# Cross-attention and routed expert layer on one core: V in two column tiles without its bias, context loaded once, first LayerNorm one batch a step

**Profile.** The page is one execution under the profiler, slowest core; times in us unless marked ns, Lnnn a source line. Parts: engine busy times, 40 slices in busy tenths (PEclk is TensorE's granted clock), DMA queues, the critical chain, the costliest instruction groups (busy, mean ns, idle before and its releaser), DMA issues.

```text
span 196.9 us, 4014 instructions
## 1 busy us (share of the span) xinstructions
PE 156.7 (80%) x1158; PEld 115.0 (58%) x1158; DVE 129.1 (66%) x370; ACT 106.8 (54%) x261; POOL 104.4 (53%) x186
## 2 busy tenths in 40 slices
...
GB/s 178 272 182 163 286 224 0 53 87 25 30 85 53 207 53 166 68 177 110 137 150 128 202 186 124 218 185 155 232 144 195 198 102 156 175 131 96 135 150 27
DMA packets 24645, 27.78 MB, mean 141 GB/s; under 512 B 3376, under 2 KB 20016, under 8 KB 24624
## 3 DMA queue, kind: packets, MB, share of 16 engines
...
HBM read 13.10 MB, written 2.10 MB: 77 GB/s over the span
## 4 chain that ended last, share of the span: by engine, by line
PE 44%; POOL 21%; DVE 12%; DMA 8%; issue 7%; ACT 5%; SPq 2%; POOLq 0%; ACTq 0%; DVEq 0%
PE bank_g L698 10%; POOL xn L344 5%; PE bank_g L639 5%; POOL rstd L323 5%; PE bank_g L595 5%; DMA ew<-in_experts 4%; PE bank_c L670 4%; DMA x_sb<-in_x 3%; DVE v_all L782 3%; PE bank_d L670 3%; POOL k_diag L350 3%; PE bank_e L626 2%; PE bank_q L649 2%; POOL rstd L338 2%; PE bank_a L575 2%
## 5 line engine op out<-in xcount | busy, mean ns | idle before, releaser
L698 PE MATMUL bank_g<-ew,hid_t 128*128 128x128 f32 x256 | 32.4, 280 | 2.0 <-ACT hid_t L495 1.5
L698 PEld LDWEIGHTS bank_g<-ew,hid_t 128*128 128x128 f32 x256 | 29.9, 191 | 6.2 <-issue 5.3
L878 DVE RECIPROCAL inv_sum<-denom 128x256 f32<-128x256 f32 x16 | 27.8, 1736 | 0.5 <-DMA denom<-heads_sb 0.5
L439 ACT ACTIVATE xn<-x_sb,shift,rstd 128x128 f32<-128x128 f32 x28 | 12.3, 486 | 26.7 <-POOL shift L330 26.7
L344 POOL TENSOR_SCALAR xn<-x,mv,rstd 128x128 f32<-128x128 f32 x32 | 25.3, 800 | 1.7
L335 POOL TENSOR_TENSOR ve<-mv,eps_sb 128x2 f32<-128x2 f32 x16 | 3.1, 195 | 42.2 <-DVE mv L848 42.2
L799 DVE TENSOR_TENSOR y_sb<-bank_g,x_b 128x256 f32<-128x256 f32 x16 | 6.8, 425 | 24.7 <-PE bank_g L698 24.6
L595 PE MATMUL bank_g<-probs_t,v_all 128*32 128x256 f32 x256 | 20.6, 447 | 0.3 <-DVE y_sb L799 0.3
L495 ACT ACTIVATE hid_t<-bank_c,ew 128x256 f32<-128x256 f32 x32 | 13.4, 472 | 11.6 <-PE bank_c L670 11.6
L320 POOL TENSOR_TENSOR ve<-mv,eps_sb 128x2 f32<-128x2 f32 x16 | 3.1, 195 | 29.4 <-DVE mv L861 29.4
L670 PE MATMUL bank_c<-xn_t,ew 128*128 128x256 f32 x64 | 18.4, 415 | 0.0
...
## 6 DMA issues: line engine op xcount, KB each, us to landing
q_stack<-q_parts SPq DMA_DIRECT2D x48, 128.0 KB, 2.2
...
denom<-heads_sb SPq DMA_DIRECT2D x16, 128.0 KB, 2.1
numer<-heads_sb SPq DMA_DIRECT2D x16, 128.0 KB, 2.1
out_y<-y_sb SPq DMA_DIRECT2D x16, 128.0 KB, 2.0
x_sb<-in_x SPq DMA_DIRECT2D x2, 768.0 KB, 5.4
...
```

Of the source, the lines that this page charges most:

```text
L439: nc.scalar.activation(xn1[:, n, q, :], x_sb[:, n, q, :], ACT.Identity, bias=shift1[:, n, q, :], scale=rstd1[:, n, q, :]).then_inc(xn1_act, 1)
L698: mm = nc.tensor.matmul(bank_g[:, 0, q * P:(q + 1) * P], hid_t[:, c, q * P:(q + 1) * P], w2_of(par, c), start=(c == 0 and q == 0), stop=(c ...
L878: nc.vector.reciprocal(inv_sum[:], denom[:]).then_inc(inv_done, 1)
```

**Timings so far.**

- median of 3 runs: 198.39 us (197.11 to 200.12)
- the profiled execution's own time: 198.65 us
- its span in the profile: 196.9 us
- busy in the span: TensorE, VectorE, ScalarE, GpSimd: 156.7, 129.1, 106.8, 104.4 us
- read from HBM, written to it: 13.10 MB, 2.10 MB

**Reference program.**

```python
def layernorm(x, eps=1e-5):
    return (x - mean(x)) / sqrt(var(x) + eps)

# 16 heads of 8 features; x is (16, 256, 128), ctx is (16, 64, 128)
Q = layernorm(x) @ Wq.T + bq
K = ctx @ Wk.T + bk
V = ctx @ Wv.T + bv
attn = softmax(Q K^T / sqrt(8)) V          # per head
x = x + attn @ Wo.T + bo
xn = layernorm(x)
e = argmax(xn.mean(tokens) @ Wr + br)      # one of 8 experts per batch
out = x + relu(xn @ W1[e] + b1[e]) @ W2[e] + b2[e]
```

**Patch.**

- V is projected in two halves of eight batches (steps 0 and 1) into bank_g. Each batch takes two products with 64 columns, one into partitions 0 to 63 and one into 64 to 127, as two column tiles. The keys are no longer doubled: the context is loaded once, with 64 columns a batch, and the weights' columns are sorted so that each tile holds the heads that its partitions need.
- V's bias is not added to V. Since the weights of a softmax sum to one, it passes through to the output as a constant row: project_bv multiplies it with Wo in step -1, and VectorE's add_bias_rows adds it to bo (bo_all), which add_bo uses.
- v_all is filled by fill_v on GpSimd with zeros and ones ahead (steps -1 and 0), and V is copied into it by four plain copies of 64 partitions and 512 elements: two on VectorE in step 0, two on ScalarE in step 1.
- K's second and third piece are projected into bank_g in steps -1 and 0, ahead of V.
- The first LayerNorm has three tables, and mostly one batch a step: the statistics run to step 10, the scalings to step 11, normalise_x to step 12. From step 4 on normalise_x takes a batch that was scaled a step before.
- On GpSimd normalise_heads stands ahead of add_bo, and the diag_k of the second and third group of K stand in steps 1 and 2. x is loaded in five pieces instead of four. The second context load is issued ahead of the second half of the constants.

```diff
-        XLOADS = [0, 1, 4, 10, B]
-        KPIECES = [(0, 4, flat(bank_g)), (4, 12, flat(bank_c)), (12, B, flat(bank_d))]
-        AHEAD = {-3: (0,), -2: (1,), -1: (2, 3), 1: (4, 5), 2: (6, 7), 3: (8, 9), 4: (10, 11), 5: (12, 13), 6: (14, 15)}
+        XLOADS = [0, 1, 2, 4, 10, B]
+        KPIECES = [(0, 4), (4, 12), (12, B)]
+        STATS_AT = {-3: (0,), -2: (1,), -1: (2,), 0: (3, 4), 1: (5,), 2: (6, 7), **{t: (t + 5,) for t in range(3, B - 5)}}
+        SCALE_AT = {-3: ((0, 1),), -2: ((1, 2),), -1: ((2, 3),), 0: ((3, 4),), 1: ((4, 5),), 2: ((5, 7),),
+                    **{t: ((t + 4, t + 5),) for t in range(3, B - 4)}}
+        XN_AT = {0: (2,), 1: (3,), 2: (4,), 3: (5, 6), **{t: (t + 3,) for t in range(4, B - 3)}}
...
+            def fill_v(half):
+                mine = v_all[:, 8 * half:8 * (half + 1)].rearrange("p b c r k -> p (b c) (r k)")
+                nc.gpsimd.tensor_copy(mine, const("v_fill").unsqueeze(1).to_broadcast([P, 8 * PAIRS, 32])
+                                      ).then_inc(vfill_done, 1)
...
                 if live(t - 3):
+                    normalise_heads(t - 3)
                     add_bo(t - 3)
-                    normalise_heads(t - 3)
...
-                for n in AHEAD.get(t, ()):
-                    scale1(n)
-                if t == 2:
+                for a, b in SCALE_AT.get(t, ()):
+                    scale1(a, b)
+                if t == -1:
+                    pool.wait_ge(cst_in[0], 16)
+                    fill_v(0)
+                if t == 0:
+                    diag_k(0, 0)
+                    fill_v(1)
+                if t == 1:
                     diag_k(1, 0)
                     diag_k(1, 1)
-                if t == 5:
+                if t == 2:
                     diag_k(2, 0)
-                if t == 6:
                     diag_k(2, 1)
...
+            def v_of(half, h):
+                act.wait_ge(v_proj, half + 1)
+                act.wait_ge(vfill_done, half + 1)
+                rows = slice(HALF * h, HALF * (h + 1))
+                mine = v_all[rows, 8 * half:8 * (half + 1)].rearrange("p b c r k -> p (b c) r k")
+                nc.scalar.copy(mine[:, :, HD * h:HD * (h + 1), 0],
+                               flat(bank_g)[rows].rearrange("p (c d) -> p c d", d=HD)).then_inc(v_act, 1)
...
+            def project_v(half):
+                if half == 0:
+                    pe.wait_ge(klo_done, len(KPIECES))
+                else:
+                    pe.wait_ge(v_dve, 2)
+                for k in range(8):
+                    for h in range(2):
+                        mm = nc.tensor.matmul(flat(bank_g)[HALF * h:HALF * (h + 1), k * HALF:(k + 1) * HALF],
+                                              ctx_sb[:, 8 * half + k, :], const("wv_t")[:, HALF * h:HALF * (h + 1)],
+                                              start=True, stop=True, tile_position=(0, HALF * h))
                 mm.then_inc(v_proj, 1)
+
+            def project_bv():
+                pe.wait_ge(cst_in[1], 16)
+                nc.tensor.matmul(bank_f[:, 0, 0:P], const("bv_rep"), const("wo_t"), start=True, stop=True
+                                 ).then_inc(bv_proj, 1)
...
-                if n == 1:
-                    pe.wait_ge(klo_done, 3)
-                if n == 2:
-                    pe.wait_ge(v_ready, 2 * 4)
-                if n == 3:
-                    pe.wait_ge(v_ready, 4 * 4)
...
+                if t == -1:
+                    dve.wait_ge(cst_in[1], 16)
+                    low_k(1)
+                    add_bias_rows()
                 if t == 0:
-                    low_k(1)
                     low_k(2)
-                if t == 1:
-                    dve.wait_ge(cst_in[1], 16)
-                    v_of(0)
-                    v_of(1)
+                    v_of(0, 0)
+                    v_of(0, 1)
+                if t == 2:
                     place_k(1)
-                if t == 2:
-                    v_of(2)
-                    v_of(3)
```

More of the change, by code:

```diff
@@ L137, in xattn_moe_kernel @@
         cst_in = [sem(f"cst_in{k}") for k in range(2)]
-        ctx_in = [sem(f"ctx_in{k}") for k in range(3)]
+        ctx_in = [sem(f"ctx_in{k}") for k in range(2)]
         kstack_in = [sem(f"kstack_in{k}") for k in range(2)]
@@ L507, in _ @@
                     high_q(t + 1)
+                if t == -1:
+                    high_k(1)
                 if live(t):
@@ L521, in _ @@
                 if t == 1:
+                    v_of(1, 0)
+                    v_of(1, 1)
+                if t == 2:
                     place_k(1)
-                if t == 3:
+                if t == 4:
                     place_k(2)
-                for n in AHEAD.get(t, ()):
-                    if n >= ON_DVE:
-                        normalise_x(n)
+                for n in XN_AT.get(t, ()):
+                    normalise_x(n)
+                if live(t + 2) and t >= 0:
+                    xn1_transposed(t + 2)
                 if live(t - 3):
@@ L731, in _ @@
                     project_k(0)
+                if t == 0:
+                    project_k(2)
                 if live(t):
```

157 lines of the change are left out of this document (71 added, 86 removed).

**Effect.** Faster: a run takes 7.1% less time than it did.

The changed kernel took 184.28 us (median of 4, 182.29 to 185.41), beside 197.9 us for the kernel before on the same chip: a ratio of 0.929, with a 95% interval from 0.918 to 0.940. That is faster, by 13.6 us. The forecast was 186.7 with a range from 182 to 193. The profiled execution took 184.64 with a span of 183.1.

What follows compares the result with a forecast made beforehand. Steps before 8 were taken as bound by V copies, a ring of waits and a low clock, later steps by TensorE. Step 8 starting at 89.1 instead of 101.01 gives 198.65 - 11.9, said as 186.7 us, range 182 to 193.

Steps and rivals of the forecast that it cites:

- three signs of being wrong: Wrong if step 1 loses more than 5 us, the ring stays at 10.9, or steps 8 to 11 exceed 8.2.
- the ring: In steps 4 to 7, loop of waits from project_o over GpSimd, transpose2, scores and logits: 10.92 us, forecast 10.0.
- Start and step 0: Context lands at 9.0, transposed maxima start at 15.95; step 1 starts at 20.7 us, before 19.91.
- V: Each V half, 32 passes of 64 columns in two column tiles, taken as 2.2 us, between 1.8 and 3.7.
- Step 1: scores_t(0) waits for k_diag on GpSimd until 24.8; step 2 starts at 32.3 instead of 30.04, 2.3 us lost.
- Steps 2 and 3: Step 2 takes 8.1 us; project_o(0) comes at 45.65 in step 3; step 4 starts at 51.55 instead of 56.71.
- Steps 4 and 5: Wait of 0.88 at the logits goes; step 5 starts at 61.55, step 6 at 73.4 instead of 80.28.
- rival B: Clock rises sooner, step 5's dense part taking 4.3 us instead of 7.75: about 183.3 in all; chance 0.17.
- Steps 6 and 7: No wait longer than TensorE's own work is left: 7.84 us each, step 8 at 89.1 instead of 101.01.
- rival D: Slower than before: clock stays near 1.2 GHz through the middle, 4.9 us per such step, 201.5; chance 0.03.
- Steps 8 to 11: One added scaling, statistics and normalise_x a step, costed at nothing as covered by slack; uncovered, up to 5.4 us in all.
- rival C: Added scalings not covered on GpSimd: 5.4 us given back, 192.1; chance 0.13 with several short unseen waits (189 to 194).

Runs made afterwards that it cites:

- the tiles in turn: Changed kernel with all V passes of one column tile issued before the other's; one run, V halves 2.94 and 3.31 us instead of 1.97 and 1.98.
- The early k_diag: Changed kernel with k_diag(0,0) moved ahead of fill_v in step -1 on GpSimd: 183.44 us, ratio 0.929 to the kernel before.
- all three edits: Changed kernel with k_diag(0,0) early, K's third k_diag group in steps 7 and 8, and 14 unread TensorE products in steps 2 to 4: 177.16 us, ratio 0.894.
- the last kernel: The kernel with all three edits plus four more unread TensorE products ahead of transpose1 in step 1: 177.13 us, ratio 0.885.
- The kernel before with one batch a step: Kernel before with only the changed kernel's first LayerNorm tables and order (normalise_heads ahead of add_bo), V as before: 190.66 us, ratio 0.967.
- The kernel with pairs: Changed kernel with the first LayerNorm's old table, two batches a step, and ScalarE's old order: 188.92 us, ratio 0.957.
- The waits filled: Changed kernel with 14 more TensorE products, results unread, in the waits of steps 2 to 4: 181.09 us, ratio 0.917.
- the lengthened scaling: Changed kernel with two more pow on GpSimd behind each scaling in steps 6 to 11; one run, steps 8.86 us long from step 8 on.

**Why the prediction was right, point by point.**

**The sum.** Forecast 11.9 us up to step 8, measured 14.3. The error of 2.4 adds up from the steps (measured less forecast): start -0.51, step 0 -0.25, step 1 +0.35, step 2 -0.74, step 3 +0.47, step 4 -0.12, step 5 -1.59, steps 6 and 7 -0.02. The 0.5 more behind step 8 gives a fifth of it back. None of the three signs of being wrong came: step 1 lost 1.8, the ring is 9.88, and steps 8 to 11 take 7.84 to 7.86.

**Start and step 0.** "I take 9.0" for the landing of the context was too late. By the row above it took 5.5 from an issue at about 1.2, so it landed near 6.7, and project_k(1) started at 8.69, held by project_q alone. The transposed maxima stood at 15.48 instead of 15.95. The load's rate fell from 83 to 70 KB per us (768 KB in 9.2, 384 in 5.5), but its time fell too, and nothing on the path waited for it. So the rule of the Trainium skill, "DMA: Bandwidth & Descriptors", section Specifications, on transfers under 512 B agrees with this trace only as to the rate; that by it "the halved load would save nothing" was my step, and the 3.7 us saved show it wrong.

**V.** 2.2 a half was taken, 1.97 measured, and the tiles in turn show why the value lies near the lower bound of 1.8: the two tiles overlap, though not wholly. The copies took 1.41 and 1.30 where 1.3 and 1.16 stood.

**Step 1.** The wait for k_diag came where it was placed, at 24.52 against 24.8, and the loss by the end of step 1 was 1.8 against 2.3. That 24.52 is so close is partly luck: the V products ended 0.8 sooner than forecast (19.39 against 20.2), and from there to scores_t it took 5.1 instead of 4.6. The early k_diag shows that the wait was real, and also that without it VectorE's maxima hold the second half of scores_t until 23.91 instead of the 25.08 of the kernel after.

**Steps 2 and 3.** Step 2 took 7.36 and not 8.1. Its terms came from steps at a granted clock of 0.61 to 0.66; here it was 0.77, with all three edits it was 7.76 at 0.69, and in the last kernel 6.39 at 1.00; that points to the clock, and no run changes the clock alone. Step 3's project_o(0) came at 45.47 against 45.65, behind k_diag and attn_t as written. Counted from the start of step 2, GpSimd's chain to it took 13.58 where 13.3 stood, and TensorE, ready sooner, only waited longer: so most of the 0.74 saved in step 2 came back as step 3's 0.47.

**Steps 4 and 5.** The ring of 10.0 was 9.88, and ScalarE's wait for shift, 26.7 us in before, is gone from the profile. The first part of step 5, from its scores to project_o, took 3.76 where 4.15 stood. The step of the prediction that was mis-sized is "step 5 runs ... from there to step 6's scores in 7.75, as before": from project_o at 64.51 to the next scores at 71.01 it took 6.50. The two part rows of step 5 in the windows show why: the granted clock was 0.50 to 65.50, the 1.2 GHz level, and 1.00 from 66.70 on, the 2.4 GHz level, and TensorE had not waited since 60.13. In before it waited 0.88 at the logits of the same step and was without a wait only from 71.05, 1.5 before project_o; now that stretch begins 4.4 before it. So rival B came true in part: 1.25 of the 3.45 that it would have brought. That the removed 0.88 is what let the clock rise sooner is argued, not shown. The kernel before with one batch a step speaks for it: it has no wait at these logits and went from project_o (69.27) to the next scores (75.22) in 5.95. The kernel with pairs speaks against it, since its step 5 kept a wait of 0.88 (9.97 less 9.09 busy) and was granted 0.86, with 5.57 for the same stretch (65.09 to 70.66). The waits filled show only that work in the waits raises the clock. What made it rise sooner in after stays open.

**Steps 6 and 7** took 7.83 and 7.85 where 7.84 was forecast, and rival D with its slow steps did not come.

**Steps 8 to 11.** The scalings were hidden, but by less than I thought. GpSimd's wait for mv, which the earlier trace rows gave with 9.1 us in three steps, is in the same steps of the kernel after:

```profile
POOL ve L347 <- DVE mv L873: 5.2, 3, 1.8
```

That reads like 1.7 us to spare a step; the lengthened scaling shows 0.30. By that, one pow more on GpSimd (0.69) would have made rival C's ring the bound.
